# Graph attention with a split product: x split unscaled, its low part by an adding DMA

## The diff under test

Tiles 4 and 5 go from plain to split products, so four tiles are plain. In the split stage x is no longer scaled: ScalarE rounds x itself (x_hi), and V goes into the weights, as the scale of the rounding to P_hi and as a factor in VectorE's subtraction to P_lo; both now go tile by tile. The low part of x is made by VectorE for group 1 alone. For the other 14 groups ScalarE writes -x_hi into x_lo, and a DMA issued by GpSimd adds x to it; x is rounded and negated two groups ahead of its products, and x_lo has 256 columns in place of 258. At the start x of the first two tiles is loaded by a transfer of its own, the first gate stands ahead of the factors, the factors of tile 0 are made alone, and there are fewer idle products. SyncE reads the flag before the last three stores, and branches before it waits for the stores.

The diff, cut to its core:

```diff
-WARM_EARLY, WARM_W, WARM_ROW = 8, 3, 4
+WARM_EARLY, WARM_W, WARM_ROW = 6, 2, 2
...
-        self.PLAIN = self.FULL + 2
+        self.PLAIN = self.FULL
...
+    def parts(self, i):
+
+        return sum(step[1] for step in self.STEPS[self.PLAIN:i + 1])
...
-        for v in range(self.c.NV):
+    def on_sync(self, sp, out, tiles=None):
+        for v in tiles or range(self.c.NV):
...
+    PLAIN_TILES = GT + PLAIN - FULL
+
+    ADDED = 2
...
-        Vx = sb("Vx", [P, VR, GT, WC])
-        Vx_hi = sb("Vx_hi", [P, WR, GT, WC], F32R)
-        Vx_lo = sb("Vx_lo", [P, WR, GT, WC], F32R)
+        V = sb("V", [P, c.NK])
+        Vx = sb("Vx", [P, PLAIN - FULL + GT, WC])
+
+        x_hi = sb("x_hi", [P, WR, GT, WC], F32R)
+        x_lo = sb("x_lo", [P, WR, GT, c.F], F32R)
...
+        def wait_for_low_x(eng, g):
+            if g < ADDED:
+                eng.wait_ge(x_lo_by_dve, g)
+            else:
+                eng.wait_ge(x_lo_added[g % WR], 16 * ((g - ADDED) // WR + 1))
...
-            return slice(PLAIN - FULL if g == 1 else 0, GT)
+            return slice(0, GT)
+
+        def x_split(g):
+            return m.x_res[:, GT * g:GT * g + GT, :][:, split(g), :] if g < OWN else x_in[:, (g - OWN) % XR]
...
-                    sp.wait_ge(Vx_ready, GT * (g - XR + 1))
+                    wait_for_low_x(sp, g - XR)
+                    sp.wait_ge(s_ready, GT * (g - XR + 1))
...
-            load_own(0)
+            sp.dma_start(m.x_res[:, 0:2, :], x_g[0][:, 0:2, :]).then_inc(own_first, 16)
+            load_own(0, first=2)
...
-            fin.on_sync(sp, out)
+            fin.on_sync(sp, out, range(NV - 3))
+            sp.wait_ge(flagged, 1)
+            flag = sp.value_load(m.taken[0:1, 0:1], min_val=0, max_val=1)
+            fin.on_sync(sp, out, range(NV - 3, NV))
+            return flag
...
         def on_sync_stored(sp):
             sp.wait_ge(fin.stored, 16 * NV)
-            sp.drain().then_inc(done, 1)
...
+            for g in range(ADDED, NG):
+                pool.wait_ge(x_neg_ready, g - ADDED + 1)
+                pool.dma_start(x_lo[:, g % WR, split(g), :], x_split(g), accum_op=ALU.add).then_inc(
+                    x_lo_added[g % WR], 16)
...
+            def factors_of(tiles):
+
+                act.wait_ge(s_ready, tiles.stop)
+                nc.scalar.activation(X[:, tiles], m.S[:, tiles], ACT.Exp, bias=shift[:],
+                                     scale=1.0 - ALPHA).then_inc(X_ready, 1)
+                if tiles.stop <= PLAIN_TILES:
+                    nc.scalar.activation(Vx[:, tiles, c.F], m.S[:, tiles], ACT.Exp, scale=ALPHA).then_inc(Vx_V_ready, 1)
+                else:
+                    nc.scalar.activation(V[:, tiles], m.S[:, tiles], ACT.Exp, scale=ALPHA).then_inc(V_ready, 1)
+
             def factors(g):
-
-                act.wait_ge(s_ready, GT * g + GT)
-                if g == VR:
-                    act.wait_ge(multiplied, FULL)
-                elif g > VR:
-                    act.wait_ge(multiplied, PLAIN)
-                    act.wait_ge(Vx_lo_ready, g - VR)
-                v = slice(GT * g, GT * g + GT)
-                nc.scalar.activation(X[:, v], m.S[:, v], ACT.Exp, bias=shift[:], scale=1.0 - ALPHA).then_inc(X_ready, 1)
-                if g == 0:
-                    gate(0)
-                nc.scalar.activation(Vx[:, g % VR, :, c.F], m.S[:, v], ACT.Exp, scale=ALPHA).then_inc(V_ready, 1)
+                factors_of(slice(GT * g, GT * g + GT))
             def scale_x(k):
                 g, t = k // GT, k % GT
-                act.wait_ge(V_ready, g + 1)
-                nc.scalar.activation(Vx[:, g % VR, t, 0:c.F], x_tile(g, t), ACT.Copy,
-                                     scale=Vx[:, g % VR, t, c.F:c.F + 1]).then_inc(Vx_ready, 1)
+                act.wait_ge(Vx_V_ready, 1 if k == 0 else 2)
+                nc.scalar.activation(Vx[:, k, 0:c.F], x_tile(g, t), ACT.Copy,
+                                     scale=Vx[:, k, c.F:c.F + 1]).then_inc(Vx_ready, 1)
             def high_x(g):
-                act.wait_ge(Vx_ready, GT * g + GT)
-                if g == 1:
-                    act.wait_ge(consts, 2)
+                wait_for_x(act, g)
                 if g > WR:
                     act.wait_ge(multiplied, c.last_step_of(g - WR) + 1)
-                nc.scalar.copy(Vx_hi[:, g % WR, split(g), :], Vx[:, g % VR, split(g), :]).then_inc(Vx_hi_ready, 1)
-
-            def scaled_group(g):
-                factors(g)
-                for t in range(GT):
-                    scale_x(GT * g + t)
-                high_x(g)
+                nc.scalar.copy(x_hi[:, g % WR, split(g), 0:c.F], x_split(g)).then_inc(x_hi_ready, 1)
+
+            def negated_x(g):
+                act.wait_ge(x_hi_ready, g)
+                nc.scalar.mul(x_lo[:, g % WR], x_hi_read[:, g % WR, :, 0:c.F], -1.0).then_inc(x_neg_ready, 1)
             def high_weights(i):
-                act.wait_ge(weighted, c.weighings(i))
-                if i >= PLAIN + PH:
-                    act.wait_ge(multiplied, i - PH + 1)
-                nc.scalar.copy(P_hi[:, i % PH, filled(i)], weights_at(i)).then_inc(hi_ready, 1)
+                for t, tile in enumerate(tiles_of(i)):
+                    act.wait_ge(weighted, c.weighings(i - 1) + t + 1)
+                    act.wait_ge(V_ready, STEPS[i][0] // GT)
+                    if i >= PLAIN + PH:
+                        act.wait_ge(multiplied, i - PH + 1)
+                    nc.scalar.activation(P_hi[:, i % PH, tile], weights_at(i)[:, tile], ACT.Copy,
+                                         scale=V[:, STEPS[i][0] + t:STEPS[i][0] + t + 1]).then_inc(hi_ready, 1)
...
-            factors(0)
+            gate(0)
+            factors_of(slice(0, 1))
             scale_x(0)
             gate(1)
+            factors_of(slice(1, GT))
             scale_x(1)
             row_half(0)
             gate(2)
             scale_x(2)
             gate(3)
             scale_x(3)
+            high_x(1)
             row_factors(1)
             for i in range(GT, FULL):
                 gate(i)
             row_half(1)
             factors(1)
-            scale_x(GT)
             gate(FULL)
-            scale_x(GT + 1)
             gate(FULL + 1)
-            scale_x(GT + 2)
-            scale_x(GT + 3)
-            high_x(1)
-            gate(FULL + 2)
-            factors(2)
-            gate(FULL + 3)
+            high_x(2)
             for i in range(PLAIN, NS):
                 k = STEPS[i][0]
                 g = k // GT
                 high_weights(i)
-                if k == GT + 2:
-                    scale_x(2 * GT)
-                    scale_x(2 * GT + 1)
-                    gate(TWO)
-                elif k == GT + 3:
-                    scale_x(2 * GT + 2)
-                    scale_x(2 * GT + 3)
-                    high_x(2)
-                    gate(TWO + 1)
+                if i > TWO and k % GT == 2 or i == NS - 4:
+                    factors(g + 1)
+                if i < TWO:
+                    if i == FULL:
+                        negated_x(2)
+                    if i == TWO - 1:
+                        high_x(3)
+                        negated_x(3)
+                    gate(i + 2)
+                    if i == FULL + 1:
+                        factors(2)
                 else:
                     for load in range(gates_due(i - 1), gates_due(i)):
                         gate(load)
-                    if k % GT == 0 and g < NG - 2:
-                        factors(g + 1)
-                        scale_x(GT * g + GT)
-                        scale_x(GT * g + GT + 1)
-                    elif k % GT == 2:
-                        scale_x(GT * g + GT + 2)
-                        scale_x(GT * g + GT + 3)
-                        high_x(g + 1)
-                    elif g == NG - 2 and i < NS - 2:
-                        scaled_group(g + 1)
+                    if k % GT == 2 and g < NG - 2:
+                        high_x(g + 2)
+                        negated_x(g + 2)
...
+                if g == 0:
+                    dve.wait_ge(own_first, 16)
                 for t in range(GT):
                     v = GT * g + t
+                    if v == 2 or v == GT:
+                        wait_for_x(dve, g)
...
-                dve.wait_ge(X_ready, k0 // GT + 1)
+                dve.wait_ge(X_ready, k0 // GT + (1 if k0 == 0 else 2))
                 if i == FULL:
                     dve.wait_ge(multiplied, GT)
                 elif i == FULL + 2:
                     dve.wait_ge(multiplied, FULL)
-                elif i == TWO:
-                    dve.wait_ge(multiplied, PLAIN)
-                elif i == TWO + 1:
-                    dve.wait_ge(lo_ready, TWO - PLAIN)
-                elif i > TWO:
-                    dve.wait_ge(lo_ready, i - PW - PLAIN + 1)
+                elif i >= TWO:
+                    dve.wait_ge(lo_ready, 2 * (i - TWO + 1) if i < TWO + PW else c.parts(i - PW))
...
+            def low_x(g):
```

(165 more changed lines are left out.)

12 lines of the change are left out of this document (6 added, 6 removed).

## The program it belongs to

```python
Wh = X @ W.T                                  # X 8192 x 256, W 256 x 256
s_i, s_j = Wh @ r[:256, 0], Wh @ r[256:, 0]
e = s_i[:, None] + s_j[None, :]
e = where(e >= 0, e, 0.2 * e)
e = where(A == 0, -inf, e)                    # A 8192 x 8192, 0 or 1
out = gelu(softmax(e, axis=1) @ Wh)
return layernorm(X + out)
```

## The kernel as it stood

| what | value |
|---|---|
| time, median of 3 runs | 221.4 us (221.02 to 222.07) |
| profiled execution: time, span of its slowest core | 222.44 us, 220.7 us |
| spans of the 8 cores | 218.5 to 220.7 us |
| TensorE busy, weight loads busy | 209.0 us (95%), 202.4 us |
| VectorE, ScalarE, GpSimd busy | 198.1 us (90%), 177.7 us (81%), 5.0 us |
| chain that ended last: TensorE, VectorE | 89%, 2% |
| hardware DMA queue | 43.52 MB, 61.9% of 16 engines |

### One profiled run, no edit

The page is one execution under the profiler, slowest core; times in us unless marked ns, Lnnn a source line. Parts: engine busy times, 40 slices in busy tenths (PEclk is TensorE's granted clock), DMA queues, the critical chain, the costliest instruction groups (busy, mean ns, idle before and its releaser), DMA issues.

```text
span 220.7 us, 4150 instructions; the slowest of 8 cores (218.5 to 220.7 us)
## 1 busy us (share of the span) xinstructions
PE 209.0 (95%) x1596; PEld 202.4 (92%) x1596; DVE 198.1 (90%) x320; ACT 177.7 (81%) x230; POOL 5.0 (2%) x18
## 2 busy tenths in 40 slices
PE   8999999999999999999999999999999999999910
PEld 7778889999999999999999999999999999999910
DVE  0578989999999999999999999999999999996850
ACT  2378899998979797979899897999999994735550
POOL 1000000000000000000000000000000000001140
PEclk9999999999999999999999999999999999999995
DMA  5999999999987766758685968679910000000211
GB/s 120 299 324 346 296 374 338 293 348 345 328 251 250 195 260 220 214 218 247 195 266 193 256 224 254 218 211 273 312 70 0 0 3 0 0 3 0 98 51 51
DMA packets 8790, 43.81 MB, mean 199 GB/s; under 512 B 960, under 2 KB 2240, under 8 KB 4800
## 3 DMA queue, kind: packets, MB, share of 16 engines
q1 hardware_dynamic: 8768, 43.52, 61.9%
HBM read 42.47 MB, written 1.05 MB: 197 GB/s over the span
## 4 chain that ended last, share of the span: by engine, by line
PE 89%; DVE 2%; ACT 0%; POOL 0%; issue 0%; POOLq 0%
PE acc L821 26%; PE acc L813 25%; PE acc L814 25%; PE acc L795 10%; PE acc L187 1%; PE acc L198 1%; PE acc L199 1%; PE acc L200 1%; DVE stats L230 0%; DVE y L248 0%; DVE weights L667 0%; DVE y L224 0%; POOLq L462 0%; POOL rstd L262 0%; ACT gates L476 0%
## 5 line engine op out<-in xcount | busy, mean ns | idle before, releaser
L813 PE MATMUL acc<-Vx_hi,P_hi 128*128 128x258 f32 x464 | 112.8, 283 | 0.0
L814 PE MATMUL acc<-Vx_lo,P_hi 128*128 128x258 f32 x464 | 112.5, 282 | 0.0
L813 PEld LDWEIGHTS acc<-Vx_hi,P_hi 128*128 128x128 f32 x464 | 87.9, 189 | 0.0
L814 PEld LDWEIGHTS acc<-Vx_lo,P_hi 128*128 128x128 f32 x464 | 87.6, 189 | 0.0
L667 DVE SCALAR_TENSOR_TENSOR weights<-R_row,X,gates 128x1024 f32<-128x1024 f32 (+1 forms) x72 | 78.3, 1130 | 2.6 <-ACT gates L476 1.4
L676 DVE TENSOR_TENSOR P_lo<-weights,P_hi 128x2048 fp32r<-128x2048 f32 (+1 forms) x30 | 66.4, 2212 | 0.9 <-ACT P_hi L517 0.9
L517 ACT CAST P_hi<-weights 128x2048 fp32r<-128x2048 f32 (+1 forms) x30 | 55.5, 1851 | 14.2 <-DVE weights L667 14.2
L821 PE MATMUL acc<-Vx_hi,P_lo 128*128 128x258 f32 x464 | 62.7, 286 | 0.0
L476 ACT ACTIVATE gates<-adj_in 128x2048 uint8<-128x2048 int32 (+2 forms) x40 | 62.0, 1561 | 0.0
L821 PEld LDWEIGHTS acc<-Vx_hi,P_lo 128*128 128x128 f32 x464 | 58.0, 189 | 1.5 <-DVE P_lo L676 0.6
L496 ACT ACTIVATE Vx<-x_in,Vx 128x256 f32<-128x256 f32 x56 | 25.2, 500 | 0.4
(11 more groups left out here) (70 smaller groups left out, 90.7 us busy)
## 6 DMA issues: line engine op xcount, KB each, us to landing
adj_in<-adjT SPq DMA_DIRECT2D x31, 1024.0 KB, 7.5
x_in<-x SPq DMA_DIRECT2D x14, 512.0 KB, 8.7
x_res<-x SPq DMA_DIRECT2D x2, 512.0 KB, 7.3
out<-y SPq DMA_DIRECT2D x8, 128.0 KB, 2.7
adj_in<-adjT SPq DMA_DIRECT2D x2, 256.0 KB, 6.3
adj_in<-adjT SPq DMA_DIRECT2D x1, 512.0 KB, 8.0
w_in<-Wr SPq DMA_DIRECT2D x1, 258.0 KB, 3.2
wT_in<-WT SPq DMA_DIRECT2D x1, 256.0 KB, 12.9
```

Of the source, the lines that this page charges most:

```text
L813: nc.tensor.matmul(m.acc[:, v, 0:WC], weight, Vx_hi[:, g % WR, place, :], start=False, stop=False)
L814: nc.tensor.matmul(m.acc[:, v, 0:WC], weight, Vx_lo[:, g % WR, place, :], start=False, stop=False)
```

## Timing with the edit

The edit saved 3.1% of the run time.

The changed kernel takes 214.74 us (median of 4 runs, 214.17 to 215.56) against 221.74 us of the kernel before on the same chip: a ratio of 0.9691, 95% interval 0.9648 to 0.9735, or 7.0 us less. The spans of the 8 cores are 211.6 to 213.1 us, where they were 218.5 to 220.7. One run further down, of the kernel with the long general path, took 238.95 us with a granted TensorE clock of 0.82 to 0.86 on four cores, and is left out of that kernel's time.

A forecast was written before the change was run, and what follows sets the result against it. The prediction took TensorE to bound the kernel, with 89% of the chain. Its terms summed as 221.4 - 1.2 - 1.2 - 1.0 - 1.2 = 216.8 us; it predicted 217.0 us, range 214.5 to 221.0.

The forecast's parts named there:

- Two tiles from plain to split: Plain stage: two tiles change to split products at 2.92 us each instead of 3.53, 2 x 0.6 = 1.2 us gained.
- an earlier first product: Start: with the factors of tile 0 alone and the gate ahead of them, first product some 1.2 us sooner.
- The steps were to tighten: Split stage: VectorE loses most of 17.8 us of low parts of x; steps tighten about 0.04 us each, 1 us in all.
- TensorE bounds the kernel: Whole kernel: TensorE holds 89% of the chain, and the change acts on its length and both ends.
- Behind the last scaling: End: the span goes on 7 us after the last scaling; taking SyncE's branch out of it is worth an estimated 1.2 us.
- ScalarE "about even": ScalarE's work: it drops the scaling and gains a negation, about even.
- The strongest way to the other side: Split stage: adding DMA late, TensorE waits about 1 us in most of 14 groups, near 229 us; chance of slower 0.11.

## Afterwards

### Why the prediction was right in direction and range, and where its terms were off

The forecast was 217.0 us, 214.5 to 221.0; measured were 214.74 us. Its terms, one by one, by the median of the 8 cores (a step is two tiles; steps of two tiles begin at tile 8; P_hi and P_lo are the high and low halves of the weights):

- Two tiles from plain to split were to bring 1.2 us, and an earlier first product another 1.2. The durations were right: the first product came 1.37 us sooner, and a split tile takes 2.86 us where a plain one took 3.53. But the two together gave 1.28 us at the first P_lo product of tile 8, not 2.4, because TensorE there waits 0.88 us for ScalarE's rounding of the first two-tile step's weights, where it did not wait before. That rounding hangs on ScalarE's order, shown by a run that moved it ahead of the next gate (tile 8 began 0.74 us sooner); that it hangs on VectorE and on the loads as well is read from the chain and not tried alone. With the old start put back in the changed kernel the first product was 1.30 us later, and the end of the span was the same, 212.44 against 212.65 us. The step that failed here is that a gain at the start would reach the end.
- The steps were to tighten by 0.04 us each, 1 us in all, because VectorE "was as full as TensorE". They tightened by 0.13 us each (5.86 to 5.73), 2.9 us in 23 steps. This is the main cause of the measured outcome: the DMA took the low parts of x off VectorE, which had set the pace of the steps. The term was mis-sized because the forecast began with "TensorE bounds the kernel", from its 89% of the chain; no row gives the 0.04 us, and what V in the subtraction adds to VectorE, 0.19 us a step, was left out. VectorE's work of a group stood back to back in 11.72 us, two steps of 5.86. Without the low part of x it has 5.48 us of work in a step, and TensorE's own 5.73 us bind. With the low part of x given back to VectorE alone, the steps went to 6.04 us and the kernel to 228.07 us, slower than before the change.
- Behind the last scaling 1.2 us were to come from SyncE's branch ahead of its wait. The stretch fell by 2.29 us, from 5.91 to 3.62, but that order was not needed for it: with the order put back alone it was 3.77 us. What does it is the shorter general path on SyncE, which is part of the change, though its lines are not among those of the diff above, and which the forecast left out: with that path at its old length as well, 90 loads more that never run, the stretch was 6.00 us and the time 217.36 us. The new order over the long path was not run. A branch over the long path is followed by 2.5 us without a record on SyncE; over the short one by 0.2.
- ScalarE "about even" held: busy for 177.7 us before and 177.8 after.
- The strongest way to the other side, an adding DMA that lands late, did not come about, but it was close in the first groups. The adding DMA landed in 10.2 us in the median of the slowest core (4.5 to 12.0), below the 14.6 us that the forecast allowed. For the first three groups it landed 0.8 to 3.8 us ahead of the first product that reads it, for the last two 11.5 us or more. In a run in which ScalarE's negation for group 3 came some 7 us later, TensorE did wait 1.24 us for it.

The sum of 4.6 us was too small by 2.4: the start and the tiles gave 1.1 us less than forecast, the steps 1.9 more (23 of the 25 steps), the end 1.1 more, and the work behind tile 54 added 0.4. In the times of the runs, 7.0 us went. So it is in part luck that the time fell into the range, 0.24 us above its lower end: the errors of the terms went both ways.

The Trainium skill, page "VectorE: DVE Perf Modes", section "The TRN2 errata — SBUF-src ops pay a fixed extra latency per instruction", gives (N + 151)/0.96 ns for an fp32 addition of two tensors, 2291 ns at 2048 elements. The trace of before agrees for the subtraction to P_lo, 2.28 us a record, though the next instruction starts after 2.20.

### What to carry to other kernels

An engine's share of the chain does not say that it sets the pace: where two engines are both near 90% busy, lay the timeline of each over one cycle, and look for the engine whose instructions stand back to back and whose cycle is as long as the interval of the steps. Back to back alone is not enough: in the changed kernel VectorE stands so too, with 5.48 us in steps of 5.73. Taking work off the pacing engine is worth the distance to the next engine's cycle and no more. Before a gain at the start is counted, look for the first place behind it where the engine waits for something that the start does not move, such as full DMA queues. Read a diff for what becomes shorter without ever running: code that a branch skipped cost 2.5 us at the end of this kernel.

### What was not expected of the hardware

- Behind the branch over SyncE's unused path 2.5 us passed at its longer size and 0.2 us with 90 loads fewer in it; with the loads put back it was 2.6 us again.
- A DMA that adds 512 KB from SBUF to SBUF took 10.2 us in the median to land, and its bytes held the DMA engines 1.8 times as long as plain loads' in the same run (198 against 356 GB/s of engine time); the plain loads of x took 15.4 us to land in place of 8.7, and no steady step was longer for it.
- With the halves handed over by whole steps, four of eight cores lost part of TensorE's clock behind a wait near 38 us (granted 0.73 in the mean of 38 to 42 us on one of them), and their P_lo products of tile 8 came 1.5 us later than the other cores', counted from the tile's first product. With tile 8 rounded ahead, TensorE waited 2.2 to 2.6 us for P_lo on all eight cores, and five of them lost part of the clock.
